# An attention and feed-forward layer on eight cores, rewritten: one program per engine, features on partitions, Strassen products chained in PSUM, attention as one stream with a kept maximum

### What is the reference?

```python
# per sequence of 2048 tokens, D = 1024, H = 4 heads of 256
x = x + attn(layernorm(x))
x = x + ffn(layernorm(x))        # h2 = (x @ W1.T + b1) @ W2.T + b2, no activation between
# attn: q, k, v = x @ Wq.T, x @ Wk.T, x @ Wv.T (per head, no 1/sqrt(d))
aw = where(causal, q @ k.T, min);  attn = softmax(aw) @ v
sq = elu(q) + 1
A_mem = (sq @ mem) / (sq @ z + 1e-06)
out = sigmoid(betas) * A_mem + (1 - sigmoid(betas)) * attn
out = out @ Wo.T + bo            # float32 in and out
```

### What does the change do?

Everything below `_build_nc` is written anew, with the same precision scheme (bf16 high and low halves, three products).

- **One stream.** Each engine runs one program from start to end without a block barrier. The projections of both sequences are `units` of 7 Strassen products of 4 slots; a slot is 12 matmuls of 512 columns into one PSUM bank. There are 10 units for a sequence (Q, K, V for each half, two of the output projection, two of the feed-forward), so 20 units x 28 slots x 12 = 6,720 matmuls where `mm3` had 7,680. The products add on in PSUM where the formulas let them.
- **Features on partitions.** The host hands over x transposed as well and transposes the result back, so the layer norm works on transposed data. VectorE makes the Strassen sums and norms, ScalarE the high halves, GpSimd the low halves of operands and results.
- **Attention.** 160 tiles of 128 keys by 512 queries for each sequence, scores 21 tiles ahead of the product with V. ScalarE copies the scores to SBUF, VectorE keeps a running maximum and later subtracts it, ScalarE takes `exp` twice (to bf16 and to float32), GpSimd subtracts for the low half. The product with V, and that with `mem`, are now three bf16 matmuls of 257 columns where one float32 matmul was. Tiles on the diagonal compute only the needed columns, and the mask is a bf16 matmul that adds -1e30.
- **Setup.** W1 stays in SBUF as bf16 halves for both column halves (1,536 matmuls as before); Strassen sums of the attention weights are made beside it, those of Wo and the folded matrix beside the first attention.

```diff
--- before.py
+++ after.py
+SLOTS = 28
+GEN = (0, 0, 0, 1, 1, 1, 2, 3, 4, 5)
+FIRST = (0, 3, 6, 7, 8, 9)
+WSEL = (0, 1, 2, 0, 1, 2, 3, 3, 4, 4)
...
+DIST = 21
+NS = 22
...
+    def tensor_slot(e, s):
...
+        acc = pb[p] if k in (0, 2, 4, 5) else pb[4 + p]
+        fresh = k in (0, 1, 3)
+        w, tk = wrg[q % 3], opnd(gi, k)
+        for c in range(4):
...
+            else:
+                lh = hi_of(w, c)[:, p * 128:p * 128 + 128]
+                ll = lo_of(w, c)[:, p * 128:p * 128 + 128]
+                rh, rl = hi_of(tk, c), lo_of(tk, c)
+            e.matmul(acc[:], lh, rh, start=(fresh and c == 0), stop=False,
+                     skip_group_check=True)
+            e.matmul(acc[:], lh, rl, start=False, stop=False,
+                     skip_group_check=True)
+            inst = e.matmul(acc[:], ll, rh, start=False, stop=(c == 3),
+                            skip_group_check=True)
+        inst.then_inc(pe_u, 1)
...
+    def tensor_attn(e, b, t):
+        T = NT * b + t
+        if t < NT:
+            h, J, kt = TILES[t]
+            r = kt - 4 * J
+            q0 = 128 * max(0, r)
...
+                e.wait_ge(a_cp, T - 1)
+            qt, ktl = hb_q[h % 2], hb_k[h % 2]
+            for c in range(2):
+                ko = c * 4096 + (kt // 4) * 1024 + (kt % 4) * 128
+                qo = c * 4096 + J * 1024
+                for dk, dq in ((0, 0), (0, 512), (512, 0)):
+                    inst = e.matmul(pb[t % 2][:, q0:512],
+                                    ktl[:, ko + dk:ko + dk + 128],
+                                    qt[:, qo + dq + q0:qo + dq + 512],
+                                    start=(c == 0 and dk + dq == 0),
+                                    stop=(r < 0 and c == 1 and dk > 0),
+                                    skip_group_check=True)
+            if r >= 0:
+                inst = e.matmul(pb[t % 2][:, q0:q0 + 128], idb[:], nmb[:],
+                                start=False, stop=True, skip_group_check=True)
+            inst.then_inc(pe_s, 1)
...
+            e.wait_ge(p_lo, X + 1)
...
+            for jj in range(max(0, kt - 4 * J), 4):
...
+                e.matmul(acc[:, 0:257], pp[:, jj * 128:jj * 128 + 128],
+                         vv[:, vo_:vo_ + 257], start=(kt == 0), stop=False,
+                         skip_group_check=True)
+                e.matmul(acc[:, 0:256], pp[:, jj * 128:jj * 128 + 128],
+                         vv[:, vo_ + 258:vo_ + 514], start=False, stop=False,
+                         skip_group_check=True)
+                inst = e.matmul(acc[:, 0:257],
+                                pp[:, 512 + jj * 128:512 + jj * 128 + 128],
+                                vv[:, vo_:vo_ + 257], start=False, stop=last,
+                                skip_group_check=True)
+            inst.then_inc(pe_pv, 1)
...
+    def gpsimd_conv(e, gi, k, c):
+        o = opnd(gi, k)
+        e.wait_ge(a_op[gi % 2], conv_no(gi, k, c))
+        e.tensor_tensor(lo_of(o, c), quarter(gi, k, c), hi_of(o, c),
+                        op=OP.subtract).then_inc(p_op[gi % 2], 1)
+
+    def gpsimd_attn(e, b, t):
+        x = t - DIST + 1
+        if 0 <= x < NT:
+            X = NT * b + x
+            h, J, kt = TILES[x]
+            q0 = 128 * max(0, kt - 4 * J)
+            e.wait_ge(a_ex, X + 1)
+            e.tensor_tensor(pt[X % 4][:, 512 + q0:1024], sb[x % NS][:, q0:512],
+                            pt[X % 4][:, q0:512], op=OP.subtract
+                            ).then_inc(p_lo, 1)
...
+    def scalar_attn(e, b, t):
...
+            e.wait_ge(pe_s, T + 1)
...
+            e.copy(sb[t % NS][:, q0:512], pb[t % 2][:, q0:512]).then_inc(a_cp, 1)
...
+            e.wait_ge(d_sub, X + 1)
...
+            e.activation(pt[X % 4][:, q0:512], sb[x % NS][:, q0:512], AF.Exp
+                         ).then_inc(a_ph, 1)
+            e.activation(sb[x % NS][:, q0:512], sb[x % NS][:, q0:512], AF.Exp
+                         ).then_inc(a_ex, 1)
...
+    def vector_attn(e, b, t):
...
+            e.wait_ge(a_mb, N + 1)
+            e.tensor_tensor(sb[x % NS][:, q0:512], sb[x % NS][:, q0:512],
+                            mbb[N % 3][:, q0:512], op=OP.add).then_inc(d_sub, 1)
...
+            elif kt > 0:
+                e.wait_ge(d_mx, mx_no(N, kt) - 1)
+                e.tensor_tensor(m[:, q0:512], m[:, q0:512], sb[x % NS][:, q0:512],
+                                op=OP.max).then_inc(d_mx, 1)
...
+        block.sync(sync_prog)
+        block.scalar(scalar_prog)
+        block.vector(vector_prog)
+        block.tensor(tensor_prog)
+        block.gpsimd(gpsimd_prog)
```

More of the change, by code:

```diff
@@ new lines, in gen_of, with first_step, kind, qkv_no @@
+def gen_of(u):
+    return 6 * (u // 10) + GEN[u % 10]
+def first_step(gi):
+    return 7 * (10 * (gi // 6) + FIRST[gi % 6])
+def kind(u):
+    return "QKVQKVWWFF"[u % 10]
+def qkv_no(u):
+    return 6 * (u // 10) + u % 10
+def qk_no(u):
+    return 4 * (u // 10) + (0, 1, None, 2, 3)[u % 10]
+def half_no(u):
+    i = u % 10
+    return 2 * (u // 10) + ((i // 3) if i < 6 else (i % 2))
+def wf_no(u):
+    return 4 * (u // 10) + u % 10 - 6
+def uses(m, n, j):
+    return (m - j + n - 1) // n
+def conv_no(gi, k, c):
+    return 28 * (gi // 2) + 4 * k + c + 1
@@ new lines, in norm_no, with load_no, tail_no, convs @@
+def norm_no(gi):
+    return 4 * (gi // 6) + (0, 1, None, None, 2, 3)[gi % 6]
+def load_no(gi):
+    return 4 * (gi // 6) + gi % 6
+def tail_no(gi, k):
+    return 7 * (gi % 6 - 2) + k
+def convs(s):
+    for gi in range(12):
+        st = s // 4 - first_step(gi)
+        k = st + 2
+        if gi % 6 == 2:
+            k = st + 1 if st >= 1 else -1
+        if 0 <= k < 7:
+            yield gi, k, s % 4
+def sums(s, off, spec):
+    for gi in range(12):
+        if s // 4 - first_step(gi) == (spec if gi % 6 == 2 else off):
+            yield gi, s % 4
@@ new lines, in norms, with finals @@
+def norms(s):
+    for gi in range(12):
+        if gi % 6 in (2, 3):
+            continue
+        st = s // 4 - first_step(gi)
+        if st == -4:
+            yield gi, s % 4
+        elif st in (-3, -2) and s % 4 < 2:
+            yield gi, 4 + 2 * (st + 3) + s % 4
+def finals(s, off, lo, hi):
+    x = s - off
+    for u in (x // SLOTS - 1, x // SLOTS):
+        if not lo <= SLOTS * u < hi:
+            continue
+        r = x - SLOTS * u
+        late = (23, 27) if u % 10 < 6 else (22, 25)
+        for e0, r0 in ((0, 5), (4, 19), (8, late[0]), (12, late[1])):
+            if r0 <= r < r0 + 4:
+                yield u, e0 + r - r0
@@ new lines, in opnd, with hi_of, lo_of, quarter @@
+    def opnd(gi, k):
+        if gi % 6 < 2:
+            return opb[k]
+        if gi % 6 == 2 and k < 2:
+            return opalt[k]
+        return opb[tail_no(gi, k) % 4]
+    def hi_of(t, c):
+        return t[:, c * 1024:c * 1024 + 512]
+    def lo_of(t, c):
+        return t[:, c * 1024 + 512:c * 1024 + 1024]
+    def quarter(gi, k, c):
+        g = src_of(gi)
+        if k == 2:
+            return t2b[c][:]
+        return (g[c][:, 0:512], g[4 + c][:, 0:512], None, g[c][:, 0:512],
+                g[c][:, 512:1024], g[4 + c][:, 0:512], g[4 + c][:, 512:1024])[k]
@@ new lines, in _build_nc @@
+    ld_const = sem("ld_const")
+    d_const = sem("d_const")
+    a_gate = sem("a_gate")
+    d_mz = sem("d_mz")
+    ld_w1 = [sem(f"ld_w1_{i}") for i in range(3)]
+    ld_w2 = [sem(f"ld_w2_{i}") for i in range(3)]
+    a_w1 = sem("a_w1")
+    p_w1 = sem("p_w1")
+    a_w2 = sem("a_w2")
+    p_w2 = sem("p_w2")
+    d_be = sem("d_be")
+    pe_m = sem("pe_m")
+    a_me = sem("a_me")
+    d_me = sem("d_me")
+    st_wm = [sem(f"st_wm{i}") for i in range(3)]
+    pe_be = sem("pe_be")
+    d_bet = sem("d_bet")
@@ new lines, in _build_nc @@
+    ld_fs = [sem(f"ld_fs{i}") for i in range(2)]
+    d_vs = sem("d_vs")
+    d_fsum = sem("d_fsum")
+    a_fh = sem("a_fh")
+    d_fl = sem("d_fl")
+    st_fo = [sem(f"st_fo{i}") for i in range(4)]
+    ld_ps = sem("ld_ps")
+    p_psum = sem("p_psum")
+    d_ph = sem("d_ph")
+    p_plo = sem("p_plo")
+    st_po = [sem(f"st_po{i}") for i in range(2)]
+    ld_w = [sem(f"ld_w{i}") for i in range(3)]
+    ld_g = [sem(f"ld_g{c}") for c in range(8)]
+    ld_bn = [sem(f"ld_bn{i}") for i in range(2)]
@@ new lines, in _build_nc @@
+    d_bn = sem("d_bn")
+    d_ba = sem("d_ba")
+    d_bv = sem("d_bv")
+    a_bs = sem("a_bs")
+    d_rn = sem("d_rn")
+    st_r = sem("st_r")
+    ld_rn = sem("ld_rn")
+    d_nm = sem("d_nm")
+    d_nr = sem("d_nr")
+    d_t1 = sem("d_t1")
+    d_t2 = sem("d_t2")
+    d_t3 = sem("d_t3")
+    d_t4 = sem("d_t4")
+    a_op = [sem(f"a_op{i}") for i in range(2)]
+    p_op = [sem(f"p_op{i}") for i in range(2)]
+    pe_u = sem("pe_u")
+    a_m1 = sem("a_m1")
+    a_u2 = sem("a_u2")
+    a_u3 = sem("a_u3")
@@ new lines, in _build_nc @@
+    d_c11 = sem("d_c11")
+    d_c22 = sem("d_c22")
+    d_c12 = sem("d_c12")
+    a_c21 = sem("a_c21")
+    d_c21 = sem("d_c21")
+    a_oh = sem("a_oh")
+    p_ol = sem("p_ol")
+    d_mn = sem("d_mn")
```

(176 more changed lines are left out.)

2411 lines of the change are left out of this document (1348 added, 1063 removed).

### Where does the old version spend its time?

The page is one execution under the profiler, slowest core; times in us unless marked ns, Lnnn a source line. Parts: engine busy times, 40 slices in busy tenths (PEclk is TensorE's granted clock), DMA queues, the critical chain, the costliest instruction groups (busy, mean ns, idle before and its releaser), DMA issues. The chain is left out here.

```text
span 4647.9 us, 49441 instructions; the slowest of 8 cores (4626.3 to 4647.9 us)
## 1 busy us (share of the span) xinstructions
PE 3666.9 (79%) x15234; PEld 1904.5 (41%) x15234; DVE 1222.5 (26%) x3325; ACT 819.4 (18%) x1642; POOL 380.9 (8%) x726
## 2 busy tenths in 40 slices
PE   5778777866887899877777578857887998968877
PEld 0233334333434565543333234324435555634433
DVE  0333343123310212222222343134301222222122
ACT  0333320031001111112222210031001111122121
POOL 0110011101110000000000011102110000000000
PEclk9999878978898879988888688968998988979887
DMA  5675522241222202231100412241222222131000
GB/s 155 226 233 170 174 97 83 86 135 69 83 80 80 87 30 76 85 115 55 37 37 19 149 55 84 89 154 50 82 81 73 82 89 89 46 114 55 19 37 19
DMA packets 191228, 415.53 MB, mean 89 GB/s; under 512 B 34050, under 2 KB 84482, under 8 KB 190978
## 3 DMA queue, kind: packets, MB, share of 16 engines
q1 hardware_dynamic: 146914, 278.10, 18.9%
q0 software_dynamic: 44064, 134.27, 7.7%
HBM read 278.04 MB, written 134.22 MB: 89 GB/s over the span
## 5 line engine op out<-in xcount | busy, mean ns | idle before, releaser
L253 PE MATMUL pb<-cA 128*128 128x512 bf16 x7104 | 1597.6, 387 | 194.7 <-DMA cA<-wv_hl 64.5
L253 PEld LDWEIGHTS pb<-cA 128*128 128x128 bf16 x7104 | 704.8, 99 | 1053.7 <-issue 261.1
L877 PE MATMUL pb<-vhb,cA 128*128 128x257 f32 x2176 | 538.4, 412 | 0.3
L877 PEld LDWEIGHTS pb<-vhb,cA 128*128 128x128 f32 x2176 | 449.5, 208 | 83.4 <-issue 8.6
L402 PE MATMUL pb<-cC 128*128 128x512 bf16 x1536 | 357.7, 396 | 76.9 <-DVE cC L359 76.9
L253 PE MATMUL pb<-cB,mT 128*128 128x512 bf16 x1536 | 351.1, 393 | 8.0 <-DVE cB L1023 8.0
L793 ACT ACTIVATE cA<-pb 128x512 f32<-128x512 f32 x320 | 191.1, 597 | 925.6 <-PE pb L253 925.6
L656 PE MATMUL pb<-memz_t,cB 128*128 128x257 f32 x512 | 198.9, 549 | 161.6 <-DVE cB L578 151.7
L402 PEld LDWEIGHTS pb<-cC 128*128 128x128 bf16 x1536 | 153.4, 101 | 281.7 <-issue 119.7
L253 PEld LDWEIGHTS pb<-cB,mT 128*128 128x128 bf16 x1536 | 154.0, 101 | 203.5 <-issue 34.5
L1078 PE MATMUL pb<-idn_t,cC 128*128 128x128 f32 x256 | 90.8, 445 | 181.8 <-DVE cC L1015 119.1
(11 more groups left out here) (103 smaller groups left out, 2375.7 us busy)
## 6 DMA issues: line engine op xcount, KB each, us to landing
cC<-w SPq DMA_DIRECT2D x64, 512.0 KB, 5.0
cB<-x SPq DMA_DIRECT2D x64, 512.0 KB, 4.3
cC<-w2t SPq DMA_DIRECT2D x32, 512.0 KB, 3.8
cC<-w2t SPq DMA_DIRECT2D x64, 256.0 KB, 5.8
cA<-wq_hl SPq DMA_DIRECT2D x64, 256.0 KB, 8.8
ln_s<-cB POOLq DMA_DIRECT2D x32, 512.0 KB, 5.2
qT_s<-cB POOLq DMA_DIRECT2D x128, 128.0 KB, 2.0
am_s<-cB POOLq DMA_DIRECT2D x128, 128.0 KB, 2.0
```

Of the source, the lines that this page charges most:

```text
L253: inst = e.matmul(acc[:, 0:512], lh if p < 2 else ll, rh if p != 1 else rl, start=(i == 0), stop=(i == n - 1))
L877: inst = e.matmul(pb[2 + jj % 2][:, 0:HD1], eS(i)[:, jj * 128:jj * 128 + 128], vhb[:, i * HD1:(i + 1) * HD1], start=(i == 0), stop=(i == 4 ...
```

### How fast was the old version?

| | |
|---|---|
| time, median of 2 runs | 4692.82 us (4629.9 to 4755.74) |
| the profiled execution's own time | 4649.39 us |
| its span | 4647.9 us |
| TensorE matmul busy | 3666.9 us, 79% of the span |
| VectorE, ScalarE, GpSimd busy | 1222.5, 819.4, 380.9 us |
| mean granted TensorE clock of the eight cores | 0.862 to 0.865 |
| float32 transposes on TensorE, by line | 91.8 + 90.8 + 84.4 + 61.5 + 41.7 us |
| longest waits of TensorE, by what it waited for | VectorE L544 174.5, L578 151.7, L1015 119.1, L844 102.0, L359 76.9 us |
| DMA | 415.53 MB, 89 GB/s over the span |

### What did the forecast say?

TensorE was taken as the bound: about 2,690 us of work at full clock, 3,020 us at an assumed mean clock of 0.89, plus 7% for holes and 20 us for start and end: 3,250 us, between 3,000 and 3,570.

### Did it help?

The kernel now needs 33.6% less time.

The changed kernel takes 3,086.26 us as the median of 11 runs, the lowest 3,066.35; the ratio to the kernel before is 0.6637, with a 95% interval of 0.659 to 0.6683. The profiled execution took 3,067.1 us, the span of its slowest core is 3,065.6 us, and the cores' granted clocks are 0.958 to 0.964 where they were 0.862 to 0.865.

A forecast was written before the change was run, and what follows sets the result against it.

The forecast's parts named there:

- The direction: Whole kernel: faster by over 2% at chance 0.97, within 2% at 0.01, slower by over 2% at 0.02.
- the limit: Kernel before: TensorE bounds it, busy for 3,667 of 4,648 us, the rest mostly waits for VectorE and weights.
- the count of TensorE's work: Whole changed kernel: 11,900 passes, 2,560 us at full clock, plus some 125 us for 576 transposes, about 2,690 us.
- the clock: Whole changed kernel: an assumed mean clock of 0.89 turns about 2,690 us of TensorE work into 3,020 us.
- the gaps: Barriers, weight reloads and layer-norm transposes, most of 980 us idle, leave the path; hand-offs in lockstep leave holes.
- The product count: TensorE's Strassen units: 6,720 passes of 512 columns, out of 11,900 in the whole changed kernel, at 215 ns each.
- the 250 ns of the prediction's reading: TensorE: a 512-column pass takes 250 ns where the granted clock is 0.81, against 215 ns at full clock.
- 7% (212 us): Whole changed kernel: 7% added to 3,020 us for close GpSimd work and holes from hand-offs in lockstep.
- The estimate of 1.1 us for a subtraction of 512 columns: GpSimd in a Q unit: each of about 60 subtractions takes an estimated 1.1 us.
- The 60 of a Q unit: GpSimd in a Q unit: about 60 subtractions take 66 us against 72 us of TensorE at full clock.
- VectorE's two passes for an attention tile: Attention: VectorE makes two passes of 0.69 us for each tile, against 2.6 us of TensorE on a full tile.
- three bf16 products of 257 columns: Product with V and memory term: they cost 771 columns where float32 took two records near 512 each.

### Why was the prediction right, and which terms were off?

**Faster, by a third.** The forecast was 3,250 us with a range of 3,000 to 3,570, against a measured 3,086.26 as the median and 3,066 as the lowest. The direction, the limit and the range held, and so did the count of TensorE's work: 2,690 us at full clock were forecast, and the trace has 2,689 (its busy time times the clock granted at each moment). Two terms of the sum were mis-sized, the clock and the gaps, and they partly cancel.

**The main cause.** In the kernel before, TensorE stood still or ran at a lower clock while other engines worked beside it in series: layer-norm transposes, the chain of the memory term, transposes of the outputs, weight reloads. Of the 1,582 us from profile to profile, 683 are idle time of TensorE (981 to 298 us), 278 are the lower clock (357 to 79) and 621 are less work of TensorE itself (3,310 to 2,689 us at full clock). So stops and clock are three fifths of the gain, and 795 of their 961 us lie outside attention and setup. There, 2,867 us before held 7,680 passes worth 1,651 us at full clock, and 1,584.5 us after hold 6,720 worth 1,445; all else fell from 1,216 us to 140: idle time from 677 to 76, the lower clock from 227 to 33, and other work of TensorE (float32 transposes, and the memory term's products, which are now made in the attention stretches) from 312 to 30.

Two experiments show the mechanism of the stops from both sides. With only the elementwise chain of the memory term taken out of the kernel before, its four query phases fell from 741 to 546.5 us with the same matmuls: 123 us were idle time and 71 us a lower clock (0.84 to 0.86, then 0.93 to 0.99). With 17 weight loads of the changed kernel asked for at the unit's start, as a stage border did before, TensorE waited for them for 220 us on a core that ended 183 us later; the fastest execution took 194 us more. So the stream has little slack to lose, some 40 us here. The other serial stretches of the kernel before (transposes for the layer norms and the outputs, 1,024 of them outside attention) were not taken out one by one; their share is read from the trace alone.

**The product count was said to be part of it, and is the smaller part.** The sum counted 960 passes less in the units, 206 us at full clock. With 960 passes put back into the units the kernel took 3,241.6 us (lowest 3,237.7), 171 us more than the change's lowest. So the eighth of the passes that Strassen's products save accounts for about a ninth of the gain.

**The clock was the term most off.** The prediction assumed a mean granted clock of 0.89 without a row for it, which made 3,020 us of 2,690. The cores' means were 0.958 to 0.964, and TensorE was busy for 2,767.6 us, 252 us less than the 3,020; at 2,689 us of work, that is a clock of 0.97 while it was busy. The value assumed is near that of the kernel before (0.862 to 0.865, and 0.90 while TensorE was busy), so the sum kept the old clock for a stream with a third of the idle time. The rows tie the clock to the stops: the stretches where the change runs passes with hardly a stop hold 1.00 (440 us of units, 436.8 us busy), the ones with more stops 0.89 (setup) to 0.99. Half clock was granted for 1,233 us of the kernel before and for 256 us after. The Trainium skill, page "TensorE: Matmul & The Clock Gate", section "What's actually happening", says that the throttled state is the default and that activity releases it. By that rule fewer stops give more clock, and the trace agrees in the units; with 960 more passes the clock even rose a little, to 0.966 to 0.971. Not every low stretch follows a stop: in the first attention of the kernel before, six stretches of 10 us on core 3 with TensorE busy throughout held 0.81, with 40 matmuls each where full clock has 48 (116 in 30 us, 259 ns each, not the 250 ns of the prediction's reading, which its sum doesn't use). That level came on cores 2 and 3 only, for 140 and 136 us, and cost core 3 some 24 us; it is no part of the main cause. What set it is open.

**The gaps were too small in the sum, and in another place.** The prediction added 7% (212 us) for holes spread over the stream, and 20 us for start and end. Most of the 980 us idle before left, as said (683 us); TensorE still idled for 298 us of 3,065.6, of which 76 us lie in the units and 113.5 us are waits in the setup. The setup took 484 us where its 1,536 passes cost 330 at full clock. Its loads of W1 and W2 stood in SyncE's queue behind 84 stores that waited 260 us for VectorE; with those stores issued from ScalarE's queue alone, the setup ended at 405 to 429 us on the four cores that kept their usual clock, 43 to 68 us earlier than on the same cores with the stores in SyncE's queue, and these cores were 38 to 69 us faster. With VectorE's weight work narrowed to 8 columns the setup ended 30 to 56 us earlier. The two don't add up: the narrowed work also shortened the stores' waits for VectorE, from 260 to 219 us, and how much is left for VectorE slowing GpSimd was not measured apart. Together: 252 us too much for the clock, 68 too little for gaps, 184 us net, which is the miss of 3,250 against 3,066. That they cancel is luck: with the measured busy time and the 7% as forecast the sum would have been 2,981 us, just below the range.

**GpSimd was close to the limit, as said, and not over it.** The estimate of 1.1 us for a subtraction of 512 columns was too low; measured means were 1.25 to 1.66 us. The 60 of a Q unit, said to be 66 us against 72 of TensorE, cost 76 us at the 1.27 us of the stretch from 700 to 800 us, yet TensorE was busy for 97.8 of those 100 us: a part of the 60 is made beside the neighbouring units, which need fewer. In the busiest stretch GpSimd is busy for 87% and TensorE for 97% (2,800 to 2,900 us of the span), and all its waits on TensorE's path in the units sum to some 64 us. VectorE's two passes for an attention tile, priced at 0.69 us each, took 0.78 to 1.06 us, and it was busy for 389 of the 524 us of the first attention.

**Attention became a fifth shorter.** The prediction priced three bf16 products of 257 columns at 771 columns against two float32 records near 512 each; attention went from 1,230 to 997 us, though the memory term is now in it. By the trace, about 70 of the 233 us are less work at full clock, 97 the clock and 66 idle time. The share of the format and that of the cut diagonal tiles were not separated by a run.

### What carries over to other kernels?

Before counting the products to be saved, divide each stage's length by its passes at full clock: here the Strassen count was worth 171 us, and idle time with the lower clock some 960. A wait removed alone can move to the next buffer or queue (moving the memory term back by one group turned 152 us of waits into 144 us elsewhere and gained about 50 us on six of the eight cores, nothing on the slowest); taking out the whole serial chain gained 194.5 us in the phases that held those 152. In a queue that works in order, don't put a store that must wait for a late engine ahead of a load that could start now.

### What did the runs show of the hardware that wasn't expected?

- **VectorE and GpSimd slow each other down.** A float32 `TENSOR_TENSOR` of 512 columns on VectorE with both inputs in SBUF takes 0.69 us alone and 1.46 to 1.64 us beside GpSimd. In the other direction, GpSimd's subtraction of 512 columns fell from 1,496 to 1,265 ns in the mean where VectorE's work in the setup was narrowed; those of 1,024 columns stayed at 2,229 ns. Instructions of VectorE in order of time (start, length) in the changed kernel:

```profile
475.78 1.64 DVE L1376 TENSOR_TENSOR g<-g 128x512 f32<-128x512 f32 x1
477.52 1.46 DVE L1388 TENSOR_TENSOR t<-g,g 128x512 f32<-128x512 f32 x1
478.91 0.68 DVE L1376 TENSOR_TENSOR g<-g 128x512 f32<-128x512 f32 x1
479.69 0.69 DVE L1388 TENSOR_TENSOR t<-g,g 128x512 f32<-128x512 f32 x1
```

  and of GpSimd in the same window; its two subtractions end at 478.43:

```profile
475.27 3.16 POOL L1790 TENSOR_TENSOR op<-g,op 128x512 bf16<-128x512 f32 x2
```

  The Trainium skill, page "SBUF — State Buffer", section "SBUF: two separate sides", says that the two share a port pair as an exclusive lock for a VectorE instruction with two SBUF inputs against a GpSimd instruction that reads SBUF. By that rule, the trace agrees: 1.46 and 1.64 us beside GpSimd, 0.68 and 0.69 once it has stopped.
- **A load at a unit's border costs more than its landing time.** The 1 MB weight load has a median of 6.9 us from issue to landing (6.8 in the run that asks for 17 of them late), and exposed it cost 13.0 us each on core 3 and 14.8 on the slowest core, up to 33.7. Why the exposed ones take twice the median is not shown.
- **The granted clock can stand at 0.81 under a TensorE that never stops**, and at 1.00 under one as busy. All clock records of the two profiles are 0.50 or 1.00 (1.2 and 2.4 GHz), but for 140 and 136 us of 0.81 on cores 2 and 3 of the kernel before, in its first attention. The same 60 us of core 3 and of core 0, busy throughout on both, with 230 matmuls (bf16 and float32) at 0.81 and 275 at 0.99:

```profile
1610.00:1670.00 60.00, 60.00 (x230) 38.00 (x229) 4.64 (x16) 11.04 (x19) 0.00 (x0) 0.81 0.03 9
...
1610.00:1670.00 60.00, 60.00 (x275) 37.61 (x274) 5.22 (x18) 15.53 (x26) 0.00 (x0) 0.99 0.12 39
```

  and in the units after, with TensorE of all eight cores busy for at least 397 of these 400 us at 1.00 (core 3 shown):

```profile
1800.00:2200.00 400.00, 400.00 (x1853) 181.32 (x1852) 193.79 (x217) 159.89 (x288) 212.58 (x175) 1.00 0.75 214
```
